# ScalarE's order within a tile of the memory turns: the exponential ahead of the attention steps

**Trace summary.** The page is one execution under the profiler, slowest core; times in us unless marked ns, Lnnn a source line. Parts: engine busy times, 40 slices in busy tenths (PEclk is TensorE's granted clock), DMA queues, the critical chain, the costliest instruction groups (busy, mean ns, idle before and its releaser), DMA issues. The chain is left out here.

```text
span 807.4 us, 14505 instructions; the slowest of 8 cores (799.9 to 807.4 us)
## 1 busy us (share of the span) xinstructions
PE 766.3 (95%) x4208; PEld 536.7 (66%) x4208; DVE 699.0 (87%) x2018; ACT 656.9 (81%) x1348; POOL 601.7 (75%) x697
## 2 busy tenths in 40 slices
PE   7778889999999999999999999999999999998886
PEld 6737556767676767666767676767676767676565
DVE  6786799999999999999999999999999997755546
ACT  6532789999999999899999999989899999975540
POOL 1542599898888898978888889898989898863410
PEclk9998899999999999999999999999999999999989
DMA  8200000020002000200020002000200000000000
GB/s 234 89 1 1 1 1 0 1 106 1 2 1 106 1 1 2 105 2 1 2 105 1 1 1 105 1 1 2 105 2 0 1 1 2 1 1 1 1 1 14
DMA packets 4520, 20.23 MB, mean 25 GB/s; under 512 B 2207, under 2 KB 2790, under 8 KB 3386
## 3 DMA queue, kind: packets, MB, share of 16 engines
q1 hardware_dynamic: 4442, 19.30, 6.8%
HBM read 19.04 MB, written 0.26 MB: 24 GB/s over the span
## 5 line engine op out<-in xcount | busy, mean ns | idle before, releaser
L982 POOL TENSOR_TENSOR k_wlow<-k_w,k_whigh 128x512 fp32r<-128x512 f32 x384 | 495.6, 1315 | 77.2 <-ACT k_whigh L1271 77.2
L1461 DVE SCALAR_TENSOR_TENSOR k_w<-bank,k_ew 128x512 f32<-128x512 f32 x512 | 346.0, 680 | 27.8 <-PE bank L1068 12.3
L1267 ACT ACTIVATE k_ew<-bank 128x512 f32<-128x512 f32 x512 | 302.8, 603 | 14.0 <-PE bank L1037 12.8
L1271 ACT ACTIVATE k_whigh<-k_w 128x512 fp32r<-128x512 f32 x384 | 244.7, 637 | 35.9 <-DVE k_w L1461 34.1
L1060 PE MATMUL bank<-k_whigh,k_thigh 128*128 128x512 f32 x384 | 215.9, 562 | 2.9 <-ACT k_kvs L1283 2.9
L1037 PE MATMUL bank<-k_pieces,k_sel 128*128 128x512 f16 x512 | 197.0, 386 | 3.9 <-DVE k_w L1461 3.5
L1068 PE MATMUL bank<-k_wlow,k_thigh 128*128 128x512 f32 x384 | 154.8, 403 | 0.0
L1065 PE MATMUL bank<-k_whigh,k_tlow 128*128 128x512 f32 x384 | 154.1, 401 | 0.0
L1063 PE MATMUL bank<-k_w,k_table 128*128 128x512 f32 x256 | 133.5, 603 | 0.0
L1037 PEld LDWEIGHTS bank<-k_pieces,k_sel 128*128 128x128 f16 x512 | 53.7, 105 | 85.2 <-issue 49.0
L1060 PEld LDWEIGHTS bank<-k_whigh,k_thigh 128*128 128x128 f32 x384 | 74.7, 195 | 25.3 <-issue 16.7
(11 more groups left out here) (303 smaller groups left out, 1123.5 us busy)
## 6 DMA issues: line engine op xcount, KB each, us to landing
k_table<-in_table SPq DMA_DIRECT2D x8, 2048.0 KB, 8.5
k_sel<-in_pair_sel SPq DMA_DIRECT2D x1, 512.0 KB
wtab<-in_w_tables SPq DMA_DIRECT2D x1, 288.0 KB, 3.1
bxcx<-in_ssm_bc SPq DMA_DIRECT2D x1, 256.0 KB, 3.9
wk<-in_wq_pk_keys SPq DMA_DIRECT2D x1, 256.0 KB, 5.3
out<-h SPq DMA_DIRECT2D x2, 128.0 KB, 2.0
e_w<-in_w SPq DMA_DIRECT2D x1, 130.0 KB
wq<-in_wq SPq DMA_DIRECT2D x1, 128.0 KB
```

The costliest lines, as they stand in the source:

```text
L982: G.tensor_tensor(wlow[:, r, :], wt[:, r, :], whigh[:, r, :].bitcast(F32), ALU.subtract).then_inc(s["wlow"], 1)
L1267: A.activation(ew[:, g % 4, :], Z[g % 4][:], ACT.Exp).then_inc(s["exp"], 1)
L1271: A.activation(whigh[:, g % RING, :], wt[:, g % RING, :], ACT.Copy).then_inc(s["whigh"], 1)
L1461: V.scalar_tensor_tensor(wt[:, g % RING, :], Z[g % 4][:], -SHIFT, ew[:, g % 4, :], ALU.is_ge, ALU.mult).then_inc(s["weight"], 1)
```

**Old kernel.**

| | before |
|---|---|
| time, median of 3 (lowest, highest) | 809.43 us (808.85, 813.38) |
| profiled execution, its time | 809.16 us |
| its span on the slowest core | 807.4 us |
| TensorE matmul busy | 766.3 us (95%) |
| VectorE busy | 699.0 us (87%) |
| ScalarE busy | 656.9 us (81%) |
| GpSimd busy | 601.7 us (75%) |

**Computes.**

```python
def _L0_ffn_ref(x, Wq_pk, pk_keys, Wq, keys_table, values_table, Wo):
    ...
    q = (x @ Wq).reshape(b, n, HEADS, DIM) * DIM ** (-0.5)
    kv_scores, indices = _pk(x, Wq_pk, pk_keys)
    ...
    k = jnp.einsum('bnhk,bnhkd->bnhd', kv_scores, keys_table[ind])
    v = jnp.einsum('bnhk,bnhkd->bnhd', kv_scores, values_table[ind])
    sim = jnp.einsum('bihd,bjhd->bhij', q, k)
    ...
    attn = jax.nn.softmax(sim, axis=-1)
    out = jnp.einsum('bhij,bjhd->bhid', attn, v)
```

**Patch.** In ScalarE's loop over tiles the exponential for two tiles ahead is issued first in each tile, ahead of the other steps of the tile. It came behind them so far, and ahead of `copy_kv` and `high_weights`, as it still does.

```diff
@@ -1322,6 +1322,8 @@
                 m, ahead = n - 1, n + 1 < N
                 for jp in range(JT):
                     g = n * JT + jp
+                    if g + AHEAD - 1 < N * JT:
+                        exps(g + AHEAD - 1)
                     if g == 2:
                         copy_scores(1)
                     if jp == 31 and n + 2 < N:
@@ -1343,8 +1345,6 @@
                             high(n + 1)
                         if jp in (25, 27):
                             copy_pieces(n + 1, (jp - 25) // 2)
-                    if g + AHEAD - 1 < N * JT:
-                        exps(g + AHEAD - 1)
                     if jp == LAG and m >= 0:
                         copy_kv(m)
                     if split(jp) and jp not in VECTOR_HIGH:
```

**Estimate beforehand.** TensorE was taken as the bound in the memory turns. A new stall of 0.6 us per turn over 14 turns, 8.4 us, on 809.4 gave 818 us, in a range of 811.5 to 824.

**Outcome.**

| | before | after |
|---|---|---|
| time, median (lowest, highest) | 809.14 us (806.96, 813.38), 4 runs | 823.34 us (821.32, 829.61), 4 runs |
| profiled execution: time, span of the slowest core | 809.16 us, 807.4 us | 821.32 us, 819.5 us |
| TensorE matmul busy | 766.3 us (95%) | 771.9 us (94%) |
| VectorE busy | 699.0 us (87%) | 697.3 us (85%) |
| ScalarE busy | 656.9 us (81%) | 657.7 us (80%) |

The account below looks back on a forecast made before the run.

Parts of the forecast that it names:

- TensorE is the bound in these turns: Memory turns: TensorE's matmuls fill all 38.00 us from 302 to 340 us, so any new wait of TensorE is lost.
- Earlier exponentials bring almost nothing: VectorE's wait for ScalarE's exponential: issuing it earlier gains near nothing, at most 1.6 us in all.
- The halves are delayed twice: Tiles 22 to 24: 0.62 us of copies and about 0.5 us of next exponential delay the halves up to 1.1 us.
- 0.24 us of slack: Between VectorE's subtraction and TensorE's transpose loads; stall 0.25 or 0.85 us a turn, taken as 0.6, 8.4 us in all.
- The other moved copies: ScalarE's moved copies other than the high halves: slack of 0.3 us or more, so nothing counted for them.
- The strongest way to the other side: VectorE is the hidden limit, earlier exponentials remove its and TensorE's waits, halves just in time: about 807 us; no own chance.

**Why the prediction was right.**

The forecast was 818 us, 811.5 to 824, slower at 0.70; measured were 823.34 us, 14.2 above the 809.14 of before, ratio 1.0182 (1.0128 to 1.0237). The direction and the place were right. The size was 5.3 us too small, and the result lies near the top of the range.

**The main cause.** ScalarE's copy of the high halves of the next turn's scores, in tile 23 of each turn, became 1.0 us late, and TensorE, which has hardly any idle time to give (its matmuls were busy for 528.1 of 532 us), waits 0.69 us a turn for what VectorE makes of it (9.6 us in 14 turns, 0 before). A turn became 0.90 us longer, 0.81 of it by this. With the new order in tiles 22 and 23 alone the kernel took 819.89 us against 807.6, ratio 1.0129; with it in all tiles but these two 809.5 us, ratio 0.9993 (0.9966 to 1.002).

- *TensorE is the bound in these turns, and only its waits count.* Held. The other engines' busy times stayed within 2 us, and 13 turns became 11.7 us longer while TensorE got a new wait of 9.6 us in 14. (The 13 turns go from one copy of the halves to the 13th behind it, on cores where VectorE does not wait for a table load, 518.6 us before.)
- *Earlier exponentials bring almost nothing, since VectorE waits just 1.6 us for them.* Held. That wait fell to 0.2 us with the whole change, and with 30 of 32 tiles changed the time did not move.
- *The halves are delayed twice, by the next exponential and by the copies that used to fill ScalarE's wait for TensorE.* Held. With the exponential first in tile 22 alone VectorE's wait for the halves grew by 0.53 us a turn and the time's ratio was 1.0049 (1.0029 to 1.0069); in tile 23 alone it grew by 0.49 us, ratio 1.0072 (1.0034 to 1.011).
- *0.24 us of slack is taken off, and the stall is 0.25 us a turn if one delay counts and 0.85 if both do, taken as 0.6.* The slack was right, the choice of 0.6 too small. Both delays come in full in every turn, 1.01 us together, and with the new order in tiles 22 and 23 alone a turn became 0.81 us longer. The single delays cost 4.2 and 3.7 us over 13 turns, both together 10.5, which leaves a slack of 0.2 us that is spent once. The 0.6 was a middle between two cases and not a reading of one, so that the forecast came as near as it did is in part luck.
- *The other moved copies have slack of 0.3 us or more and cost nothing.* This is the term that was missed. It is true only while the halves are in time: with tiles 22 and 23 left as they were, the other 30 cost nothing (0.1 us in 13 turns). Behind late halves ScalarE runs later and that slack is used up. Setting the last attention block's transposed copy in tile 26 back too cost 1.1 us more in 13 turns, and TensorE's weight loads then waited 4.8 us for it, not 0.2. With these three tiles in the new order the 13 turns took 530.3 us, as with all 32, so no other step is needed for the rest.
- *The strongest way to the other side, about 807 us: VectorE as a hidden limit that earlier exponentials relieve.* It did not come: VectorE's idle time grew, in front of the halves, from 4.8 to 19.0 us.

The 13 turns leave 2.5 us of the 14.2 outside. The cores with the shortest span, which had no wait for the table either, went from 799.9 to 813.4 us, 13.5 more. The rest lies within the spread of single executions, and where the 1.8 us between 11.7 and 13.5 arise was not traced.

The Trainium skill ("Perfetto Trace Analysis", section "Optimization Strategy") advises to find the gaps on the most contended engine and then to ask which instruction ends them. Here that engine is TensorE, its new gap is the one of 9.6 us, and the answer leads in two steps to ScalarE's order, where the time can be won or lost although ScalarE is busy for 80% only.

**What to carry to other kernels.**

In an engine's program order, a step that waits for another engine should stand behind the short steps that are ready, when those feed somebody: here 0.52 us of copies filled a wait that had to be waited out in any case. Before "most urgent first" is applied to all tiles, ask who waits for the step that is moved ahead (1.6 us in all) and who waits for those that are moved back (4.8 us already, in every turn). Slacks of steps on one chain are not to be judged one by one: two delays of 0.5 us against one slack of 0.2 cost 10.5 us together and 7.9 us as the sum of each alone, and a step that had slack loses it once the one before it is late. And before two medians over cores are subtracted, look whether single cores hold an event of their own: turns with a late table load, each 1.5 us longer, made the whole change look 1.4 us worse than the new order in tiles 22, 23 and 26, where the cores without such a turn show 0.1 us.

**What the runs showed of the hardware.**

TensorE's weight loads stand idle for some 0.27 us ahead of many matmuls in every kernel here, and a releaser named at such a gap can mean nothing. In the kernel before, 14 of the loads for the transposes of the halves (L1027) had 3.8 us of it under "issue"; with 30 of 32 tiles changed it was 3.8 us under ScalarE's score pieces, and the time's ratio was 0.9993. What costs is idle time on top of that gap. The 9.6 us ahead of the late halves came with 7.7 us of idle time at the matmul itself, and 13 turns 10.5 us longer. But a row of the matmul is no condition: with the new order in tile 22 or in tile 23 alone only the load waited, 0.2 us a turn, with nothing at the matmul, and 13 turns still took 4.2 and 3.7 us more.

A small wait of VectorE for a transfer can cost more than itself. In the kernel before, core 0 waited 0.3 us for the table and core 5 waited 1.0 us, and each had one turn of 41.3 us where the cores without the wait had 39.8. Waits of 0.2 us left the turns as they were (one core each with tiles 22, 23 and 26 and with all tiles but 22 and 23 in the new order).
